# A two-layer product-feature tower on eight cores: loads reordered, the far products' operand and place changed, the start-up reordered

### What is the reference?

```python
e = stack([tbl_f[ids[:, f]] for f in range(32)], axis=1)      # 512 x 32 x 64
def cin(h, h0, W, b):
    Wr = W.reshape(W.shape[0], h.shape[1], h0.shape[1])
    return relu(einsum('bhd,bmd,ohm->bod', h, h0, Wr) + b[None, :, None])
x1 = cin(e, e, W1, b1)                    # 128 outputs from 32 x 32 products
x2 = cin(x1[:, :64], e, W2, b2)           # 128 outputs from 64 x 32 products
z = sum(concatenate([x1[:, 64:], x2], axis=1), axis=-1)
h = relu(concatenate([z, dense_ctx], axis=1) @ W_top1 + b_top1)
y = relu(h @ W_top2 + b_top2) @ W_top3
```

### Which lines change?

The SyncE order becomes: units' layer-1 loads (`same`, `roll` 0 to 3, sides) ahead of the previous unit's layer-2 loads (`roll` 4 to 7), stores one at a time between them, and the two top weights last. The gathers of units 6 and 7 come after all of unit 0's remainders on POOL. For units 1 and later ScalarE copies the near side into a PSUM bank and the far product is formed there; unit 2's far product moves from the end of unit 0's work into unit 1's, and TensorE takes the far tile of unit t + 1 inside layer 2 of unit t. In the start-up relu1(0) and products2(0, 0) go ahead of the split of the layer-2 weights, products1(0, 0) ahead of the w1 sum, and products1(1) and its near operand come from the PSUM copy of `same`.

```diff
+FIRST_TILES = 8
+def step_of(unit, q):
+    return mults2(unit).index(("whole" if q in whole(unit) else "part", q))
+def far_at(unit):
+    return step_of(unit, 6 if unit == 1 else 2)
...
+        def far_feat(unit):
+            return feat_x[far_rows(unit)] if unit == 0 else far_bank[far_rows(unit)]
...
 (POOL)
-                for k, q in enumerate(rests_pool(t)):
+                for q in rests_pool(t):
                     form_rest(t, q)
-                    if t == 0 and k < (U - GATHERED_FIRST) * NG:
-                        gather(GATHERED_FIRST + k // NG, k % NG)
                 if t == 0:
-
+                    for u in range(GATHERED_FIRST, U):
+                        for n in range(NG):
+                            gather(u, n)
...
 (SyncE)
             store(1)
-            store(2)
             sp.wait_ge(s_store[1], 16)
             load_same(1)
             load_roll(1, 0)
             load_roll(1, 1)
             load_sides(1)
+            store(2)
             store(3)
             load_layer1(2)
             load_layer2(1)
+            store(4)
             load_xa(1)
-            load_layer2(2)
+            store(5)
             for u in range(3, U):
                 load_layer1(u)
+                load_layer2(u - 1)
                 load_xa(u - 1)
-                load_layer2(u)
                 if u == 3:
-                    for later in range(4, U):
-                        store(later)
-                    for dst, src in ((wt1_sb, wt1), (wt2_sb, wt2)):
-                        sp.dma_start(dst[:], src).then_inc(s_head, 16)
+                    store(6)
+                    store(7)
+            load_layer2(U - 1)
+            for dst, src in ((wt1_sb, wt1), (wt2_sb, wt2)):
+                sp.dma_start(dst[:], src).then_inc(s_head, 16)
             load_xa(U - 1)
...
 (VectorE, products1 and products_far)
-                    if u < EARLY:
-                        dve.wait_ge(s_same[u], 16)
-                        x = same[:, u]
-                    else:
-                        dve.wait_ge(s_same_ps, u - EARLY + 1)
-                        x = same_ps
+                    dve.wait_ge(s_same_ps, u)
+                    x = same_ps
...
-                    near, distant = x_sides[held, 0], x_sides[held, 1]
-                    dve.wait_ge(s_sides[1], (u // 2 + 1) * 32)
-                    if u >= 2:
-                        dve.wait_ge(s_sides[0], u // 2 * 32)
-                    dve.wait_ge(s_split_x, far(u) - 1)
-                nc.vector.tensor_tensor(feat_x[held], near, distant, ALU.mult).then_inc(s_far, 1)
+                    dve.wait_ge(s_near_ps, far(u) - 1)
+                    near, distant = far_bank[held], x_sides[held, 1]
+                nc.vector.tensor_tensor(far_feat(u), near, distant, ALU.mult).then_inc(s_far, 1)
...
 (VectorE, order)
+            products1(0, 0)
             dve.wait_ge(s_w1, 16)
             nc.vector.tensor_tensor(w1_sb[:], w1ab_sb[:, 0], w1ab_sb[:, 1], ALU.add).then_inc(s_w1_ready, 1)
-            products1(0, 0)
...
             split_far(0)
+            products2(0, 0)
             dve.wait_ge(s_w2_part, 1)
             nc.vector.tensor_tensor(w2_rest[:, NWF - NW:], ...)
-            products2(0, 0)
...
             products2(0, 3)
+            products2(0, 4)
             products1(1, 0)
+            products2(0, 5)
             products1(1, 1)
             products_far(1)
-            products2(0, 4)
-            split_far(1)
-            products2(0, 5)
             dve.wait_ge(s_w2_rest, 1)
             products2(0, 6)
+            split_far(1)
             products1(EARLY, 0)
             products2(0, 7)
             products1(EARLY, 1)
-            products_far(EARLY)
             sum1(1)
-            split_far(EARLY)
             for t in range(1, U - 1):
                 products2(t, 0)
+                if t == 1:
+                    products_far(EARLY)
                 products2(t, 1)
+                if t == 1:
+                    split_far(EARLY)
...
 (ScalarE)
+            def copy_near(u):
+                held = far_rows(u)
+                act.wait_ge(s_sides[1], (u // 2 + 1) * 32)
+                if u >= 2:
+                    act.wait_ge(s_sides[0], u // 2 * 32)
+                    act.wait_ge(s_split_x, far(u) - 1)
+                nc.scalar.activation(far_bank[held], x_sides[held, 0], ACT.Copy).then_inc(s_near_ps, 1)
...
+            relu1(0)
-            act.wait_ge(s_w2, 32)
+            act.wait_ge(s_w2, 16)
             nc.scalar.activation(w2_part[:, NWF - NW:], w2_raw, ACT.Copy).then_inc(s_w2_part, 1)
-            relu1(0)
...
 (TensorE)
-            pe.wait_ge(s_w2, 32)
-            pe.wait_ge(s_w2_rest, 1)
-            pe.wait_ge(s_first_roll, 4)
-            layer2(0, mults2(0)[:FIRST_STEPS])
+            pe.wait_ge(s_w2_whole, 16)
+            pe.wait_ge(s_first_roll, 3)
+            layer2(0, mults2(0)[:1])
+            pe.wait_ge(s_w2_rest, 1)
+            layer2(0, mults2(0)[1:step_of(0, FIRST_TILES)])
             layer1(1)
-            layer2(0, mults2(0)[FIRST_STEPS:])
-            layer1(EARLY)
+            layer2(0, mults2(0)[step_of(0, FIRST_TILES):])
+            layer1(EARLY, MULT1[:T1])
             for t in range(1, U):
...
-                layer2(t, mults2(t))
+                layer2(t, mults2(t)[:far_at(t)])
+                if t < U - 1:
+                    layer1(t + 1, MULT1[T1:])
+                layer2(t, mults2(t)[far_at(t):])
                 if t + EARLY < U:
-                    layer1(t + EARLY)
+                    layer1(t + EARLY, MULT1[:T1])
```

More of the change, by code:

```diff
@@ L70, in mults2 @@
     return tuple(order + [("rest", q) for q in range(T2 - REST_LAG, T2) if q in parts(unit)])
-FIRST_STEPS = 7
+FIRST_TILES = 8
[3 more added lines that the diff above has]
+    return step_of(unit, 6 if unit == 1 else 2)
 ROLL_SLOTS = 3
@@ L176, in build @@
         s_first_same, s_first_roll = sem("s_first_same"), sem("s_first_roll")
-        s_w1, s_w1x, s_w2, s_consts, s_head, s_ctx = sem("s_w1"), sem("s_w1x"), sem("s_w2"), sem("s_consts"), sem("s_head"), sem("s_ctx")
+        s_w1, s_w1x, s_w2, s_w2_whole, s_consts, s_head, s_ctx = sem("s_w1"), sem("s_w1x"), sem("s_w2"), sem("s_w2_whole"), sem("s_consts"), sem("s_head"), sem("s_ctx")
         s_same = [sem(f"s_same{s}") for s in range(SLOTS)]
@@ L185, in build @@
         s_part, s_rest_dve, s_rest_pool = sem("s_part"), sem("s_rest_dve"), sem("s_rest_pool")
-        s_same_ps = sem("s_same_ps")
+        s_same_ps, s_near_ps = sem("s_same_ps"), sem("s_near_ps")
         s_xa_ps = [sem(f"s_xa_ps{i}") for i in range(A_ARR)]
@@ L279, in load_same @@
                     last = u - SLOTS
-                    if last < EARLY:
+                    if last == 0:
                         sp.wait_ge(s_pair1, made1(last, T1 // GROUP - 1))
-                        if last == 0:
-                            sp.wait_ge(s_far, far(0))
+                        sp.wait_ge(s_far, far(0))
                     else:
-                        sp.wait_ge(s_same_ps, last - EARLY + 1)
+                        sp.wait_ge(s_same_ps, last)
                 sp.dma_start(same[:, u % SLOTS], same_src(u)).then_inc(s_same[u % SLOTS], 16)
@@ L402, in split_far @@
                     dve.wait_ge(s_mult1, mult1(u - 1, FAR))
-                split_rows(split_x[held], feat_x[held], part_x[held], minus_sb[held, 1:2]).then_inc(s_split_x, 1)
+                split_rows(split_x[held], far_feat(u), part_x[held], minus_sb[held, 1:2]).then_inc(s_split_x, 1)
             def products2(u, p):
@@ L500, in _ @@
                 products2(t, 5)
+                products2(t, 6)
                 if nxt and nxt % 2 == 0:
                     products_far(nxt)
-                products2(t, 6)
                 if t >= UNITS_FIRST:
@@ L546, in round_far @@
                     act.wait_ge(s_split_x, far(u) - 1)
-                nc.scalar.activation(part_x[held], feat_x[held], ACT.Copy).then_inc(s_part_x, 1)
+                nc.scalar.activation(part_x[held], far_feat(u), ACT.Copy).then_inc(s_part_x, 1)
             def round_part(u, tiles):
@@ L559, in round_part @@
                                      ACT.Copy).then_inc(s_part, len(tiles))
+            def copy_near(u):
[5 more added lines that the diff above has]
+                nc.scalar.activation(far_bank[held], x_sides[held, 0], ACT.Copy).then_inc(s_near_ps, 1)
             def copy_same(u):
                 act.wait_ge(s_same[u % SLOTS], ((u - 1) // SLOTS + 1) * 16)
-                if u > EARLY:
+                if u >= EARLY:
                     act.wait_ge(s_pair1, made1(u - 1, T1 // GROUP - 1))
@@ L620, in _ @@
             act.dma_start(spread_sb[:], spread).then_inc(s_spread, 16)
-            act.dma_start(w2_whole[:], w2[:, 0:NWF]).then_inc(s_w2, 16)
+            act.dma_start(w2_whole[:], w2[:, 0:NWF]).then_inc(s_w2_whole, 16)
             act.wait_ge(s_picked, 1)
@@ L628, in _ @@
             round_far(0)
-            act.wait_ge(s_w2, 32)
+            relu1(0)
```

(29 more changed lines are left out.)

### What did one profiled run look like?

The page is one execution under the profiler, slowest core; times in us unless marked ns, Lnnn a source line. Parts: engine busy times, 40 slices in busy tenths (PEclk is TensorE's granted clock), DMA queues, the critical chain, the costliest instruction groups (busy, mean ns, idle before and its releaser), DMA issues.

```text
span 168.1 us, 2094 instructions; the slowest of 8 cores (161.3 to 168.1 us)
## 1 busy us (share of the span) xinstructions
PE 150.4 (89%) x511; PEld 94.5 (56%) x511; DVE 132.8 (79%) x128; ACT 111.0 (66%) x318; POOL 130.2 (77%) x105
## 2 busy tenths in 40 slices
PE   7876978599889889973899999999999999999985
PEld 5643534166336453642454885587468737868764
DVE  0239599999999990057999998799998994899841
ACT  3016780471369990592898997988899699988101
POOL 1777449999549999184689999996999999999400
PEclk9999999999999999999559999999999999999999
DMA  3098799799961699899930699299229003000000
GB/s 49 16 226 296 120 263 265 221 155 364 278 203 74 178 265 247 253 254 231 261 124 0 207 254 301 97 245 310 88 93 271 13 0 125 3 0 4 0 0 0
DMA packets 16110, 26.69 MB, mean 159 GB/s; under 512 B 2274, under 2 KB 4450, under 8 KB 16098
## 3 DMA queue, kind: packets, MB, share of 16 engines
q1 hardware_dynamic: 14722, 24.19, 52.0%
q10 hardware_dynamic: 864, 1.84, 3.4%
q0 software_dynamic: 512, 0.53, 2.0%
HBM read 21.97 MB, written 0.92 MB: 136 GB/s over the span
## 4 chain that ended last, share of the span: by engine, by line
PE 50%; DMA 23%; SPq 11%; issue 7%; DVE 6%; POOL 2%; ACT 1%; DVEq 0%; ACTq 0%
PE banks L726 11%; PE banks L722 11%; PE banks L723 10%; DMA roll<-rows 9%; PE banks L706 8%; PE banks L716 7%; SPq L292 7%; DMA rows<-gathered 5%; DMA x_sides<-rows 4%; DMA gathered<-in_table,idx 3%; DVE feat L417 3%; POOL gathered L241 2%; SPq L299 2%; DMA ids_sb<-in_ids 1%; DVE feat L382 1%
## 5 line engine op out<-in xcount | busy, mean ns | idle before, releaser
L250 POOL TENSOR_TENSOR rest<-feat,part 128x512 fp32r<-128x512 f32 x83 | 111.3, 1373 | 19.8 <-ACT part L558 15.1
L417 DVE TENSOR_TENSOR feat<-banks,roll 128x1024 f32<-128x1024 f32 x64 | 75.1, 1212 | 4.5 <-ACT banks L570 3.2
L558 ACT ACTIVATE part<-feat 128x512 fp32r<-128x512 f32 (+1 forms) x64 | 56.9, 906 | 12.5 <-DVE feat L417 8.1
L722 PE MATMUL banks<-part,w_part 128*128 128x512 f32 x103 | 48.1, 467 | 3.8 <-ACT part L558 3.8
L726 PE MATMUL banks<-rest,w_part 128*128 128x512 f32 x103 | 42.8, 445 | 1.3 <-POOL rest L250 1.3
L723 PE MATMUL banks<-part,w_rest 128*128 128x512 f32 x103 | 41.2, 400 | 0.0
L706 PE MATMUL banks<-feat,w_sb 128*128 128x512 f32 x64 | 29.5, 601 | 4.1 <-DVE feat L382 4.1
L591 ACT ACTIVATE banks<-banks,consts_sb 128x64 f32<-128x64 f32 x104 | 30.1, 300 | 0.0
L716 PE MATMUL banks<-feat,w_whole 128*128 128x512 f32 x50 | 27.2, 627 | 3.1 <-DVE feat L417 3.1
L722 PEld LDWEIGHTS banks<-part,w_part 128*128 128x128 f32 x103 | 19.5, 189 | 15.4 <-ACT part L558 9.7
L726 PEld LDWEIGHTS banks<-rest,w_part 128*128 128x128 f32 x103 | 20.1, 195 | 10.7 <-issue 3.7
(11 more groups left out here) (54 smaller groups left out, 77.5 us busy)
## 6 DMA issues: line engine op xcount, KB each, us to landing
roll<-rows SPq DMA_DIRECT2D x56, 256.0 KB, 5.5
xa<-x SPq DMA_DIRECT2D x14, 256.0 KB, 2.5
same<-rows SPq DMA_DIRECT2D x7, 256.0 KB
x_sides<-rows SPq DMA_DIRECT2D x14, 128.0 KB, 6.7
wt_sb<-in_wt SPq DMA_DIRECT2D x2, 512.0 KB, 8.2
rows<-gathered SPq DMA_DIRECT2D x7, 128.0 KB, 8.1
feat<-in_w ACTq DMA_DIRECT2D x1, 704.0 KB
feat<-in_w1ab ACTq DMA_DIRECT2D x1, 512.0 KB
```

What stands on the lines that cost most here:

```text
L250: nc.gpsimd.tensor_tensor(rest[:, k], feat2[:, q], part[:, k].bitcast(F32), ALU.subtract).then_inc(s_rest_pool, 1)
L417: nc.vector.tensor_tensor(feat2[:, tiles], xa_ps[:, i].unsqueeze(1).to_broadcast([P, GROUP, N]), roll[:, u % ROLL_SLOTS, g * GROUP:(g + 1) ...
L558: nc.scalar.activation(part[:, first:last + 1], feat2[:, tiles[0]:tiles[-1] + 1], ACT.Copy).then_inc(s_part, len(tiles))
L722: nc.tensor.matmul(ps, w2_part[:, w], part[:, k], start=start, stop=False)
```

### How long did it take before?

| | before |
|---|---|
| time, median of 3 (range) | 170.78 us (169.82 to 178.85) |
| profiled execution | 169.89 us, span of its slowest core 168.1 us |
| spans of the eight cores | 161.3 to 168.1 us |
| mean granted TensorE clock of the cores | 0.969 to 1.000 of full speed |
| busy: PE / DVE / ScalarE / POOL | 150.4 / 132.8 / 111.0 / 130.2 us |
| moved by DMA | 26.69 MB |

### Did it help?

Run time went down by 4.2%.

The changed kernel is faster: a ratio of 0.9577 to the kernel before, 95% interval 0.9494 to 0.9661; its median is 163.32 us (162.65 to 179.06, 4 runs), against the forecast of 164.0. The ratio leaves disturbed executions of either kernel out (those of 177 to 179 us, for example), so it isn't the quotient of medians over all runs. The profiled execution took 162.65 us, with a span of 160.8 us on its slowest core, 157.2 to 160.8 us over the eight.

What follows compares the result with a forecast made beforehand. TensorE is busy from 90 us on, so the gain lies in its earlier waits (11.0 us) and slow clock (about 3.4 us). 5 + 2 + 1 - 1 = 7 us gave 164.0 us, range 159.5 to 169.0.

Steps and rivals of the forecast that it cites:

- the four stores and the weights: Unit 4's loads were issued only after these, with DMA engines full; DVE stood 8.00 us for rolls, 3.01 us for sides.
- 5 us for the queue: Before unit 4: most of 11 us DVE idling goes, with TensorE waits of 2.6 and 1.2 us and mostly the slow clock.
- 2 for the operands: Between 20 and 60 us: PSUM operands shorten DVE's products; DVE gains about 6 us, TensorE perhaps 2.
- 1 for the start: At the kernel's start: the new start-up order gives up to 1 us.
- less 1 for ScalarE's copies and the far tile's later place: ScalarE's extra copies, about 0.6 us each, and the far tile's later place take back perhaps 1 us.
- a way to the other side: Far tile waits inside layer 2, unit 2's x1 comes later, queue stands, idling returns one unit on: about 172 us.
- The far product: On DVE between 20 and 60 us: 5.40 us once from two SBUF operands, near 1 with a PSUM operand.
- the slow clock: TensorE from 80 to 90 us, behind its longest idle stretch: mean 0.66 of full speed, costing about 3.4 us more.

### Why the forecast of 164.0 us was right in its total and not in its steps

**The main cause.** The changed kernel took 163.32 us, a ratio of 0.9577 (0.9494 to 0.9661). The gain hangs on the order of the one in-order load queue: with the whole old order of stores, loads and gathers in the changed kernel nothing of it is left (170.91 us, ratio 1.0064). Most of that is one edit, that the two top weights, 1 MB that nothing needs before the end, no longer stand ahead of unit 4's rolls. With them put back alone in the changed kernel the ratio is 0.9895 (167.16 us): 3.2 of the 4.2 per cent are gone, DVE idles 4.70 us for the rolls and TensorE 2.79 us in the slowest core. The second cause is the PSUM operand, which gave 0.9825 alone; undone in the changed kernel it cost by the medians about 4 us, as much as the weights, but over too wide a spread (164.77 to 168.47 us) to rank the two.

**The stores.** The forecast blamed the four stores and the weights alike for the late loads. Before, the queue did stand from 60.2 to 64.8 us for the store of unit 4, which had been issued behind a megabyte of rolls:

```profile
SPq L286 <- DMA rows<-gathered: 4.5, 1, 4.5
```

Yet with the stores of units 4 and 5 put back right ahead of unit 4's loads, the kernel took 162.45 us (0.9568), no more than the changed one. So their place costs nothing once the weights and the rolls of unit 3's second half are out of the way; what it costs behind these rolls, or together with the weights, was not run. The weights' place does not carry all of the queue's part: by the ratios the whole old order costs 1.7 per cent more than the weights alone, about 3 us. Which of the later second-half rolls, the later gathers and unit 1's earlier loads carries that was not run apart.

**Terms that were added up, and do not add.** The failed step is the sum of 5 us for the queue, 2 for the operands and 1 for the start, less 1 for ScalarE's copies and the far tile's later place. The queue alone gave 0.9853 (about 2.5 of 170 us), half of its 5: DVE lost its wait for the DMA and stood 1.7 to 6.2 us for TensorE, whose layer-1 matmuls free the product buffer, and a slow far product of 7.0 us came into the new place in four cores. The operands alone gave 0.9825 (about 3 us), not 2. The start and the later far tile, which together were to give nothing, gave about 2. That these parts come to about 7 us, as forecast, is luck: the errors cancel, and the parts do not even add. Inside the changed kernel the queue is worth 1.0064 - 0.9577, or about 8 us.

**The start and the far tile.** What the two bring depends on the other parts. With the new queue and the PSUM operands they bring about 2 us (164.20 and 164.94 us without them, 161.29 to 162.94 us with them, the stores of units 4 and 5 in their old place). With the new queue and SBUF operands they bring nothing (167.35 us without, 167.37 with). With the old queue and the PSUM operands they cost 3.4 us (167.48 without, 170.91 with). Unit 0's layer 2 does start 2.5 us earlier, at a median of 20.3 us over the cores instead of 22.9, but TensorE then waits 1.55 us for rounded tiles near 23 us, and on most cores up to 2.0 us near 45 us, in layer 2 of unit 1. The start and the later far tile were not told apart.

**Why they cost with the old queue.** The forecast named a way to the other side: a later far tile delays x1 of unit 2, and the single queue stands behind that. The traces show this much of it. With the PSUM operands alone the loads of unit 2's x1 are issued at a median of 48.3 us over the cores; with the new start and the later far tile added, at 51.3. With the new queue they move likewise, from 50.2 to 53.6 us. Under the old order unit 4's loads stand behind them, and go from 57.7 to 62.3 us, which is the time of the kernel before: the early start is used up. Under the new order they are issued at 56.1 us all the same, as only two stores and a short wait stand between. Then comes ScalarE's new order. It copies the near side of unit 4 to PSUM before it rounds two tiles that TensorE needs, and with the late loads it stood 1.12 to 3.56 us at that copy on all eight cores; TensorE's longest wait was 2.03 to 5.37 us, against 1.11 to 2.40 us with the PSUM operands alone. No run moves this copy by itself, so its share is read from the traces and not measured.

**The far product.** It was to shrink from 5.40 to near 1 us with a PSUM operand, and took 0.69 to 0.71 us in every unit. With both operands in SBUF the same size took anything between 0.68 and 7.01 us. Before, it ran from 39.53 to 44.93 us beside an unbroken run of GpSimd that ended at 44.37:

```profile
34.67 8.74 POOL L250 TENSOR_TENSOR rest<-feat,part 128x512 fp32r<-128x512 f32 x7
43.38 0.99 POOL L268 TENSOR_TENSOR w_rest<-w_whole,w_part 128x384 fp32r<-128x384 f32 x1
```

In the kernel with the queue's order alone it ended 0.56 us after another such run, at 75.25 us. The Trainium skill (SBUF — State Buffer, section "Who interferes with whom") says that a VectorE instruction with two SBUF inputs contends with a GpSimd instruction that reads SBUF, and that one with at most one SBUF input, outside the 2-port modes, does not. The trace agrees: 0.70 us with a PSUM operand while GpSimd was busy without a gap, up to 7.01 us without one. Such contention can outlast several GpSimd instructions of 1.3 us each, and does not always cost: in another core of the kernel with the new queue alone a far product with both operands in SBUF took 0.99 us in the midst of a GpSimd run from 35.45 to 45.18 us. What decides between the two was not found.

**The clock.** The forecast put the slow clock behind the idle stretch into most executions. The profile of before shows it there in one core of eight, the slowest (0.66 from 80 to 90 us). With the new start and the old queue, where the idling came in longer pieces, all eight cores had a cut clock from 70 to 80 us; behind the wait of 5.37 us it was 0.50 for some 3 us. From the granted clocks between 60 and 90 us this is worth 1.7 to 3.5 us a core, an estimate, and with the long waits it can account for the 3.4 us that this kernel lost against the one with the PSUM operands alone, of whose cores one had a cut clock. The length of the wait does not decide by itself: with the weights put back a wait of 2.89 us left the clock at 1.00 in one core, and one of 2.39 us brought it to 0.83 in another. The Trainium skill (TensorE: Matmul & The Clock Gate, section "HAM oscillation — how this bites in real kernels") describes such a loss: a wait for a DMA between bursts of matmuls, and a cold start of each next burst. The trace agrees: 0.63 us a matmul after the wait of 5.37 us, 0.39 once the clock was full again.

### What carries over to other kernels?

In a kernel with one in-order load queue, put each transfer by the time at which it is first read: a megabyte that is needed at the end cost 4.7 us here where it stood in front of loads that an engine was about to wait for. The same holds for an in-order engine: a copy that waits for a late load holds up all that stands behind it. Do not add up gains that act before the same wait; test the parts inside the changed kernel as well as alone, as a part can be worth 2.5 us alone and 8 beside the others, and another can help or cost by what stands beside it. Where VectorE and GpSimd run side by side, a two-operand product in VectorE was steady with one operand in PSUM, and took up to ten times as long with both in SBUF.

### What did the runs show that was not expected?

- An earlier start did not help by itself: the changed kernel without its new queue started layer 2 at about 20.4 us on most cores, issued unit 4's loads no earlier than the kernel before (62.3 us, median over the cores), and took 170.91 us (ratio 1.0064).
- The slowest core of a profiled execution is often one in which unit 0 starts late: layer 2 begins at 26.57 us in the slowest core of the changed kernel (19.6 to 22.8 in the others), at 26.99 us with the weights put back, at 27.59 us with the stores put back. In the first of these ScalarE stood 6.48 us before unit 0's relu, TensorE 4.61 us behind it, and the clock was 0.50 from 20 to 26 us; what held ScalarE was not found.
- Four rolls took 2.63 to 4.28 us to issue right behind the weights, over the eight cores, and 2.48 to 2.55 us without the weights there. Why issuing them takes longer was not found.
